# Where ScalarE copies a value tile: ahead of a step's two exponentials or behind them, in a streamed attention layer

## What was changed

In the last step of pairs 0 and 1, the word of the value tile (`V2`, `V4`) stands ahead of `E0` and `E1` instead of behind them. This holds for the six chunks after the first; the first chunk takes these two pairs from `FIRST`, which is unchanged. Of the engines that act on `V`, TensorE has no work at `E0` and `E1`, so its order is the same as before; ScalarE's copy of the tile comes before the two exponentials.

```diff
@@ -53,11 +53,11 @@
     ('S E0 E1 W0 W1 W2 W3 X M1 R0',
      'S E0 V1 E1 Z K H L X B1',
      'S E0 E1 F W4 W5 W6 C A X M0 Q',
-     'S E0 E1 V2 X B0'),
+     'S V2 E0 E1 X B0'),
     ('S E0 E1 W0 W1 W2 W3 X M1',
      'S E0 V3 E1 Z K H L X B1',
      'S E0 E1 F W4 W5 W6 C A X M0',
-     'S E0 E1 V4 X B0'),
+     'S V4 E0 E1 X B0'),
     ('S E0 V5 E1 W0 W1 X M1',
      'S E0 V6 E1 Z K H J0 L X B1',
      'S E0 E1 F W2 W3 W4 A X R1 M0',
```

## The computation

```python
def _L0_rec_ref(M, x, mask, Wq, Wkv, bkv, Wo, bo, W1, b1, W2, b2):
    e, M_dim = M.shape                       # 512, 512
    h, dh = (HEADS, DIM_HEADS)               # 8, 64
    q = (M @ Wq.T).reshape(e, h, dh).transpose(1, 0, 2)
    kv = x @ Wkv.T + bkv                     # x is 6250 x 256
    k, v = jnp.split(kv, 2, axis=-1)
    n = x.shape[0]
    k = k.reshape(n, h, dh).transpose(1, 0, 2)
    v = v.reshape(n, h, dh).transpose(1, 0, 2)
    sim = jnp.einsum('hid,hjd->hij', q, k) * dh ** (-0.5)
    sim = jnp.where(mask, sim, -1000000000.0)
    attn = jax.nn.softmax(sim, axis=-1)
    out = jnp.einsum('hij,hjd->hid', attn, v)
    out = out.transpose(1, 0, 2).reshape(e, h * dh)
    out = out @ Wo.T + bo
    m = layer_norm(out + M)
    ffn = jax.nn.relu(m @ W1.T + b1) @ W2.T + b2
    return layer_norm(ffn + m)
```

## The kernel as it stood

| what | value |
|---|---|
| time, median of 3 runs | 678.7 us (677.03 to 678.87) |
| span of the profiled execution, first to last instruction | 675.9 us |
| busy TensorE, VectorE, ScalarE, GpSimd | 93%, 81%, 54%, 38% |
| mean granted TensorE clock | 0.983 |
| chain that ended last, by engine | PE 55%, DVE 16%, SPq 11%, issue 5%, DMA 4%, ACT 4%, POOL 3% |
| one copy of a value tile, 49 of them | 565 ns median |

### One profiled run, no edit

One profiled execution on the slowest core, in us unless ns is written; L12 is line 12 of the kernel. 1 busy time (PEld: TensorE's weight loads), 2 busy tenths in 40 slices (PEclk: granted clock), 3 DMA queues, 4 the chain that ended last, 5 costly groups with the idle time before them and its releaser, 6 DMA issues.

```text
span 675.9 us, 10712 instructions
## 1 busy us (share of the span) xinstructions
PE 628.5 (93%) x3382; PEld 393.6 (58%) x3382; DVE 548.6 (81%) x797; ACT 363.6 (54%) x659; POOL 255.3 (38%) x312
## 2 busy tenths in 40 slices
PE   4999999999999999999999999999998786999996
PEld 3775565545565565655555566555654344688884
DVE  4889999999999999899999999899998826333334
ACT  5576566566665566556665565556564313333332
POOL 3662632264224632164226522363212405422224
PEclk9899999999999999999999999999999798899999
DMA  8079889888898899888997999888787981033221
GB/s 286 11 204 224 219 206 257 215 202 219 232 224 202 214 216 244 209 204 210 238 237 182 221 228 232 207 217 213 197 201 182 264 243 67 32 97 99 90 87 62
DMA packets 56099, 128.30 MB, mean 190 GB/s; under 512 B 15856, under 2 KB 20976, under 8 KB 55792
## 3 DMA queue, kind: packets, MB, share of 16 engines
q1 hardware_dynamic: 45296, 101.97, 59.2%
q10 hardware_dynamic: 10752, 25.70, 14.0%
HBM read 23.80 MB, written 1.05 MB: 37 GB/s over the span
## 4 chain that ended last, share of the span: by engine, by line
PE 55%; DVE 16%; SPq 11%; issue 5%; DMA 4%; ACT 4%; POOL 3%; ACTq 2%; DVEq 0%; POOLq 0%
PE tail L944 14%; PE slot L890 12%; SPq L387 10%; DVE st L745 7%; PE slot L1002 7%; PE slot L997 7%; PE tail L816 6%; PE slot L816 6%; DVE prob L734 4%; DMA pt<-st 2%; ACT prob L579 2%; PE tail L953 2%; ACTq L631 2%; DMA wq_raw<-in_wq 1%; PE slot L848 1%
## 5 line engine op out<-in xcount | busy, mean ns | idle before, releaser
L579 ACT ACTIVATE prob<-prob,negmax 128x896 f32<-128x896 f32 x224 | 233.6, 1043 | 199.0 <-DVE negmax L734 192.0
L734 DVE CUSTOM_DVE_ANT_0 prob<-slot,lower,negmax_old 128x896 f32<-128x896 f32 x224 | 246.2, 1135 | 24.8 <-PE slot L890 24.6
L745 DVE STREAM_TRANSPOSE st<-prob 128x896 f32<-128x896 f32 x224 | 235.3, 1089 | 11.5 <-DMA pt<-st 11.3
L944 PE MATMUL tail<-pt,val 128*64 128x512 f32 x784 | 183.9, 606 | 5.9 <-ACT outT_sb L610 4.7
L944 PEld LDWEIGHTS tail<-pt,val 128*64 128x64 f32 x784 | 51.5, 138 | 100.7 <-issue 93.7
L890 PE MATMUL slot<-k_hi,q_hi 64*128 64x448 f32 x448 | 94.6, 416 | 8.2 <-DVE negmax L734 4.3
L890 PEld LDWEIGHTS slot<-k_hi,q_hi 64*128 64x128 f32 x448 | 42.7, 184 | 75.6 <-issue 67.7
L890 PE MATMUL slot<-k_hi,q_lo 64*128 64x448 f32 x448 | 83.4, 364 | 0.0
L890 PE MATMUL slot<-k_lo,q_hi 64*128 64x448 f32 x448 | 83.1, 363 | 0.0
L467 POOL TENSOR_TENSOR total<-total,alpha 128x8 f32<-128x8 f32 x28 | 5.8, 207 | 186.1 <-ACT alpha L635 186.1
L489 POOL TENSOR_TENSOR k_lo<-k_raw,k_hi 128x896 fp32r<-128x896 f32 x27 | 57.1, 2114 | 3.9 <-POOL k_hi L486 0.2
(11 more groups left out here) (127 smaller groups left out, 846.0 us busy)
## 6 DMA issues: line engine op xcount, KB each, us to landing
pt<-st SPq DMA_DIRECT2D x672, 112.0 KB, 3.1
pt<-st ACTq DMA_DIRECT2D x224, 112.0 KB, 3.4
w_raw<-in_w SPq DMA_DIRECT2D x32, 256.0 KB, 2.8
x_raw<-in_x SPq DMA_DIRECT2D x13, 448.0 KB, 4.2
mask_raw<-in_mask SPq DMA_DIRECT2D x7, 448.0 KB, 4.8
mt_raw<-in_mt SPq DMA_DIRECT2D x2, 512.0 KB, 7.2
wo_raw<-in_wo SPq DMA_DIRECT2D x1, 1024.0 KB, 6.6
m_res<-in_mn SPq DMA_DIRECT2D x1, 1024.0 KB, 5.4
```

Of the source, the lines that this page charges most:

```text
L579: nc.scalar.activation(unit, unit, ACT.Exp, bias=negmax[:, p, u:u + 1], scale=-1.0, accum_out=psumrow[:, p, u:u + 1]).then_inc(exp_done, 1)
L734: nc.vector.tensor_tensor_reduce(out=prob[:, i % 2, h].rearrange("p (b n) -> p b n", b=2), in0=slot[:, j, :, :HALF], in1=lower[:, i].rearr ...
L745: nc.vector.transpose(st[:, g].rearrange("p b (h k) (t i) -> p h k b t i", h=2, t=2)[:, h, :, :, t2], prob[:, i % 2, h].rearrange("p (k b ...
L944: last = nc.tensor.matmul(outT[DH * h:DH * h + DH], val[:, val_at(i, parity ^ (p < 0)), head(p, h)], moving, start=(i == 0), stop=(i == KT ...
```

## Timing with the edit

New time over old: 0.9889, so faster.

The changed kernel takes 670.26 us (median of 4 runs, 669.96 to 671.21) against 678.39 us of the kernel before in the same measurement (677.03 to 678.87). The ratio is 0.9889, with a 95% interval of 0.9875 to 0.9903: 1.1% faster, which is 7.5 us by the ratio (the medians differ by 8.1). The forecast was 674.4 us with a range from 671.5 to 679.0, so the direction was right and the gain is larger than the range allowed.

A forecast was written before the change was run, and what follows sets the result against it. TensorE and VectorE were taken to pace each other in the six later chunks. Saving TensorE's stalls gave at most -6.6 us, cut by a third to -4.3 us: 674.4 us, range 671.5 to 679.0.

The forecast's parts named there:

- a stall of TensorE: After pair 1's last step: TensorE idles before value tile 5, once a chunk, six times, 6.6 us in all.
- pair 0's copy is worth nothing: After pair 0's last step the bank's next user is a value tile a whole step later; earlier copy frees nothing.
- the exponentials do not suffer: Pair 1's last step: first exponential moves from 273.35 to about 273.6; both have 4 us before VectorE transposes them.
- The strongest way to a slower kernel: Copies waiting for products push exponentials onto VectorE's path: twelve of 0.56 us, about 685.4 us; slower 0.10.
- a third was taken off: Saving cut from -6.6 to -4.3 us, since VectorE and the chain of transposing DMA issues leave little room behind.
- the most that could be had: TensorE's waits before value tile 5, once a chunk in six chunks, all saved: at most -6.6 us.

## Afterwards

### Why the prediction had the cause right and the size too small

**The cause.** The change saves a stall of TensorE. Value tiles pass through one PSUM bank. After pair 1's last step TensorE wants that bank again at once, for the first value tile of pair 2. Before, ScalarE emptied the bank only after two exponentials, and TensorE stood idle 1.1 us in each of the six chunks that have the changed order, 6.6 us in the waits of the trace; after, that wait is gone and the kernel is 1.1% faster (670.26 us against 678.39, ratio 0.9889). Four experiments show it, each beside 677.3 us of the kernel before. With that one copy moved alone the kernel took 669.34 us; with pair 0's copy moved alone, 677.75 us (ratio 1.0002). With ScalarE's new order kept and TensorE held at that place for 1.4 us a chunk, 679.78 us. And with ScalarE's old order kept, but TensorE given 1.94 us of other products before it wants the bank, 671.5 us.

**Right: pair 0's copy is worth nothing.** The prediction said that after pair 0's last step the bank's next user comes a step later, so that an earlier copy frees nothing. Moved alone, that copy changed the time by a ratio of 1.0002, interval 0.9989 to 1.0015.

**Right: the exponentials do not suffer.** The strongest way to a slower kernel was that the copies, which now wait for their products in front of the exponentials, push these onto VectorE's path, at 12 times 0.56 us. The delay is there: ScalarE's waits in front of its value copies grew from 1.1 us to 27.3 us. But in the changed kernel's trace, in the chunk for which the rows are shown, the two exponentials end at 272.9 us, and VectorE, which has the next scores to mask first, transposes them from 275.18, 2.3 us later. The delay ends in that slack. The prediction gave them 4 us; that is the time from the start of the second exponential to the transposes before the change (274.42 to 278.43 us), and from its end, at 275.56, it was 2.9.

**Wrong: a third was taken off, for lack of room behind.** The prediction took -6.6 us for the most that could be had and cut it to -4.3 us (a third off is -4.4), because VectorE and the chain of transposing DMA issues were thought to leave little room; it worked out no number for that. That is the step that failed: the whole saving went through. VectorE's 81% busy and the DMA queue's 11% of the chain that ended last are averages over the whole span; the room has to be read in the stretch that holds the stall. One pair 2, before and then after, in the table of stretches (window, its length, busy us of PE, PEld, DVE, ACT and POOL with the number of instructions, granted clock of TensorE, DMA share, GB/s):

```profile
276.32:295.55 19.23, 18.42 (x106) 10.70 (x107) 17.37 (x27) 11.21 (x21) 9.20 (x9) 1.00 0.80 198
```

```profile
273.07:291.05 17.98, 17.23 (x101) 9.89 (x102) 17.30 (x26) 11.16 (x21) 8.89 (x11) 1.00 0.82 209
```

Of the 19.23 us VectorE worked 17.37, so 1.86 us were free in this pair, more than the stall; after, 0.68 us are left. (Two more chunks of the kernel before also have 1.86.) These 1.86 us are two waits for TensorE's scores, of 0.65 and 1.21 us, which the prediction had itself read and then discounted. (TensorE's busy time is no measure here, because the window goes by VectorE's start of the pair, and TensorE is further ahead of it after the change.) The DMA issues had room too. In the same two stretches SyncE's queue waited 2.6 us before, and 2.2 us after, for the products with the values to have read the buffers that its next transfers fill:

```profile
SPq L383 <- PE tail L944: 2.6, 1, 2.6
```

```profile
SPq L383 <- PE tail L944: 2.2, 1, 2.2
```

VectorE's waits until DMAs had moved its transposed blocks away hardly changed (11.3 us over the whole span before, 11.0 after). So a large share of the chain that ended last did not make the queue a limit on this gain.

**Wrong, by a little: the stall is larger than its idle time in the trace.** The trace gave 1.10 us of idle TensorE a time, 1.14 in the chunk that the prediction quoted. Counted in that chunk from the start of the last score products to the start of the products of pair 2's first value tile (tile 5), the old gap is 276.07 - 274.54 = 1.53 us, by this row of the kernel before,

```profile
274.54 0.40 PE L890 MATMUL slot<-k_hi,q_lo 64*128 64x448 f32 x2
```

and the new one, without a stall, 271.58 - 271.29 = 0.29 us. The difference is 1.24 us, and this chunk's pair 2 became 19.23 - 17.98 = 1.25 us shorter. In the other five chunks the gap fell from 1.46 or 1.47 us to 0.30, and in four of them pair 2 became 1.15 to 1.17 us shorter. In the remaining one pair 2 was short before (18.29 us), and the gain shows in pairs 1 and 2 together, 0.95 + 0.22 = 1.17 us. Added up over the six chunks this is about 7.1 us, within the interval of the measured gain (0.97% to 1.25% of 678.39 us is 6.6 to 8.5 us). So the sum without the third would have been 678.7 - 6.6 = 672.1 us, and with the stall at its full size 671.6; the rest down to 670.26 us is not traced, and the four times of the kernel before are themselves spread over 1.8 us. VectorE's waits for scores fell by 7.2 us, as much as the profiled span; with pair 1's copy moved alone these two were 6.4 and 8.3 us, so the exact match should not be made much of.

The idle time is counted from a modelled end of the last product, and products that follow each other without a stall start before that end (271.58 against 271.29 + 0.37 = 271.66), so the idle time leaves out that overlap. The Trainium skill says in "Perfetto Trace Analysis", section "Tensor Engine Instruction (MATMUL, LD_WEIGHTS)", that the profiler estimates the end of a TensorE instruction rather than observing it; the 0.08 us of overlap here do not contradict it, but no run tells an estimated end from products that really overlap.

The same page of the Trainium skill, section "Optimization Strategy" under "Identifying Performance Opportunities", advises to find the gaps on the engine that limits, to see which semaphore each waits on, and to make that dependency start sooner or end faster. This case agrees: the copies of value tiles were as long as before (565 ns median before, 567 after), and the one of tile 4 only started sooner.

### What to carry to other kernels

Where one PSUM bank serves several producers in turn, look up for each copy out of it who wants the bank next and how soon; a copy whose successor comes at once belongs ahead of other work on its engine, and one whose successor is a step away can stay where it is (here the two copies were worth 1.1% and nothing). Giving the producer other work first did nearly as well as moving the copy (671.5 against 669.34 us, with intervals that overlap). And before a stall is discounted, read the room of the next engine in that very stretch, as its length less the engine's busy time, and not from its share of the whole span.

### What the runs showed of the hardware that was not expected

In these traces ScalarE issues DMAs before arithmetic that precedes them in its program. In the last step of pair 1 of the kernel before, its order was exponential, exponential, copy, four DMA issues. The first issues start at 274.58 us, 0.16 us after the second exponential began, while the copy runs at 275.46 us:

```profile
274.42 1.04 ACT L579 ACTIVATE prob<-prob,negmax 128x896 f32<-128x896 f32 x1
274.58 1.16 ACTq L631 DMA_DIRECT2D pt<-st  x2
...
275.46 0.56 ACT L588 COPY val<-tail 128x512 f32<-128x512 f32 x1
```

After the change the first issue starts at 271.17 us, ahead of the second exponential at 271.80 us. It follows the end of VectorE's second maximum in both traces (274.38 and 271.05 us), on which the second exponential waits, by 0.20 and 0.12 us. The next group of issues starts at 285.17 us before and 280.68 us after, both 0.11 us behind the end of the key products that the last instruction ahead of them waits for, and after the change 0.32 us ahead of that instruction's own start (281.00). That an issue goes out once the waits of all earlier instructions are met fits these four places; no run was made to test it.
